# Task weights merged by 64-row products in the two row halves of the array

## The edit

A block's product is split by rows into two, of 64 rows (8 features) each. `spread` shrinks to 128 x 16 x 8: a product has 128 columns. The two products of a block go to different merging banks, and four blocks fill two banks. There are three merging banks, and one bank for the up products in place of two, which both halves of a tile use in turn. The up and down products are cut into pieces (eight and four per step) that stand between the bursts of merging. A move still takes 512 columns, in runs of 8 features in place of 16.

```diff
+MERGE_BANKS = 3
+ROW_TILES = 2
+TILE_ROWS = P // ROW_TILES
+TILE_SPREAD = SPREAD // ROW_TILES
...
-        merging = core.banks(stack, "ffn_merging", 2)
-        up_psum = core.banks(stack, "ffn_up_psum", HALVES)
+        merging = core.banks(stack, "ffn_merging", MERGE_BANKS)
+        up_psum = core.banks(stack, "ffn_up_psum", 1)
...
-                def merge_unit(n, blocks):
-                    if n >= 2:
+                def merge_units(n, blocks):
+                    if n + 1 >= MERGE_BANKS:
                         pe.wait_ge(merge_moved, n - 1)
                     for i, block_of in enumerate(blocks):
-                        last = nc.tensor.matmul(merging[:, n % 2, i * 2 * P:(i + 1) * 2 * P], block_of,
-                                                spread[:].rearrange("p b f -> p (b f)"), start=True, stop=True)
-                    last.then_inc(merge_done, 1)
+                        for r in range(ROW_TILES):
+                            rows = slice(r * TILE_ROWS, (r + 1) * TILE_ROWS)
+                            last = nc.tensor.matmul(merging[:, (n + r) % MERGE_BANKS, i * P:(i + 1) * P], block_of[rows],
+                                                    spread[rows].rearrange("p b f -> p (b f)"), start=True, stop=True)
+                            if i == len(blocks) - 1:
+                                last.then_inc(merge_done[r], 1)
...
                 for m in range(HIDDEN_TILES):
-                    if m < HIDDEN_TILES - 1:
-                        merge_first(m + 1)
-                    up(m)
-                    merge_second(m)
+                    for j in range(2):
+                        if m < HIDDEN_TILES - 1:
+                            merge_first(m + 1, j)
+                        if m > 0:
+                            down(m - 1, j)
+                    for j in range(2):
+                        if m < HIDDEN_TILES - 1:
+                            merge_first(m + 1, 2 + j)
+                        up(m, j)
+                    for j in range(2):
+                        merge_second(m, j)
+                        up(m, 2 + j)
                     if m > 0:
-                        down(m - 1)
-                down(HIDDEN_TILES - 1)
+                        down(m - 1, 2)
+                    merge_second(m, 2)
+                    if m > 0:
+                        down(m - 1, 3)
+                    up(m, 4)
+                    up(m, 5)
+                    merge_second(m, 3)
+                    up(m, 6)
+                    up(m, 7)
+                for j in range(4):
+                    down(HIDDEN_TILES - 1, j)
...
-                    for j in range(MERGE_UNITS):
-                        n = second_units(k) + j
-                        dve.wait_ge(merge_done, n + 1)
-                        d = 2 * SPREAD * j
-                        nc.vector.tensor_tensor(
-                            merged_2[k % 2][:, :, d:d + 2 * SPREAD].rearrange("p b (i f) -> p i b f", f=SPREAD),
-                            merging[:, n % 2, :].rearrange("p (i b f) -> p i b f", b=BATCH, f=SPREAD),
-                            base_2[:, k, d:d + 2 * SPREAD].rearrange("p (i f) -> p i f", f=SPREAD).unsqueeze(2)
-                            .to_broadcast([P, 2, BATCH, SPREAD]), ALU.add).then_inc(merge_moved, 1)
+                    for j in range(MERGE_UNITS // 2):
+                        d = 4 * SPREAD * j
+                        for r in range(ROW_TILES):
+                            n = second_units(k) + 2 * j + r
+                            part = slice(r * TILE_SPREAD, (r + 1) * TILE_SPREAD)
+                            dve.wait_ge(merge_done[r], n // ROW_TILES + 1)
+                            nc.vector.tensor_tensor(
+                                merged_2[k % 2][:, :, d:d + 4 * SPREAD].rearrange("p b (i f) -> p i b f", f=SPREAD)[:, :, :, part],
+                                merging[:, n % MERGE_BANKS, :].rearrange("p (i b f) -> p i b f", b=BATCH, f=TILE_SPREAD),
+                                base_2[:, k, d:d + 4 * SPREAD].rearrange("p (i f) -> p i f", f=SPREAD)[:, :, part]
+                                .unsqueeze(2).to_broadcast([P, 4, BATCH, TILE_SPREAD]), ALU.add).then_inc(merge_moved, 1)
```

More of the change, by code:

```diff
@@ L1581, in ffn_tiles @@
         ("gw2_wide", [P, CHUNKS, P]), ("gb2_wide", [P, 1]),
-        ("spread_mask", [P, SPREAD]), ("task_b1", [GATE_ROWS, HIDDEN]), ("task_b2", [GATE_ROWS, DIM]))}
+        ("spread_mask", [P, TILE_SPREAD]), ("task_b1", [GATE_ROWS, HIDDEN]), ("task_b2", [GATE_ROWS, DIM]))}
     return xn_t, gate_t, gate_tiles
@@ L1615, in merged_ffn_block @@
         gates_by_token = sb("gates_by_token", [GATE_ROWS, TOKENS])
-        spread = sb("spread", [P, BATCH, SPREAD])
+        spread = sb("spread", [P, BATCH, TILE_SPREAD])
         bias_1 = sb("bias_1", [P, HIDDEN_TILES, BATCH])
@@ L1634, in merged_ffn_block @@
         bias_1_ready = sem("bias_1_ready")
-        merge_done = sem("merge_done")
+        merge_done = [sem(f"merge_done{r}") for r in range(ROW_TILES)]
         merge_moved = sem("merge_moved")
@@ L1664, in _ @@
                 for m in range(HIDDEN_TILES - 2):
-                    sp.wait_ge(merge_done, first_units(m) + MERGE_UNITS)
+                    for r in range(ROW_TILES):
+                        sp.wait_ge(merge_done[r], (first_units(m) + MERGE_UNITS) // ROW_TILES)
                     load_1(m + 2)
-                    sp.wait_ge(merge_done, second_units(m) + MERGE_UNITS)
+                    for r in range(ROW_TILES):
+                        sp.wait_ge(merge_done[r], (second_units(m) + MERGE_UNITS) // ROW_TILES)
                     load_2(m + 2)
@@ L1681, in merge_first @@
-                def merge_first(m):
-                    if m > 0:
-                        pe.wait_ge(task_1_loaded[m % 2], 16 * ((m + 1) // 2))
-                    for j in range(MERGE_UNITS):
[L1685 to L1702, removed]
-                        last.then_inc(up_done, 1)
@@ new lines, in merge_first, with merge_second @@
+                def merge_first(m, j):
+                    if m > 0 and j == 0:
+                        pe.wait_ge(task_1_loaded[m % 2], 16 * ((m + 1) // 2))
+                    c, q = divmod(j, MERGE_UNITS // 4)
+                    merge_units(first_units(m) + 2 * j, [task_1[m % 2][:, c, 4 * q + i, :] for i in range(4)])
+                def merge_second(k, j):
+                    if j == 0:
+                        pe.wait_ge(task_2_loaded[k % 2], 16 * (k // 2 + 1))
+                    merge_units(second_units(k) + 2 * j, [task_2[k % 2][:, 4 * j + i, :] for i in range(4)])
@@ new lines, in up @@
+                def up(m, piece):
+                    half, quarter = divmod(piece, 4)
+                    if piece == 0:
+                        pe.wait_ge(merge_moved, first_units(m) + MERGE_UNITS)
+                    if quarter == 0 and HALVES * m + half > 0:
+                        pe.wait_ge(hidden_ready, HALVES * m + half)
+                    for i in (2 * quarter, 2 * quarter + 1):
+                        b = half * (BATCH // HALVES) + i
+                        for c in range(CHUNKS):
+                            last = nc.tensor.matmul(up_psum[:, 0, i * SEQ:(i + 1) * SEQ], merged_1[m % 2][:, c, b, :],
+                                                    xn_t[:, c, b * SEQ:(b + 1) * SEQ], start=c == 0, stop=c == CHUNKS - 1)
+                    if quarter == 3:
+                        last.then_inc(up_done, 1)
@@ L1709, in down @@
+                def down(k, piece):
+                    if piece == 0:
+                        pe.wait_ge(merge_moved, second_units(k) + MERGE_UNITS)
+                    if piece % 2 == 0:
+                        pe.wait_ge(hidden_ready, HALVES * k + piece // 2 + 1)
+                    for t in (2 * piece, 2 * piece + 1):
                         for j in range(2):
@@ L1713, in down @@
                                                     start=False, stop=k == HIDDEN_TILES - 1, skip_group_check=True)
-                        if k == HIDDEN_TILES - 1 and t % 2 == 1:
-                            last.then_inc(down_ready, 1)
-                    if k < HIDDEN_TILES - 1:
+                    if k == HIDDEN_TILES - 1:
+                        last.then_inc(down_ready, 1)
+                    elif piece == 3:
                         last.then_inc(down_step_done, 1)
@@ L1724, in _ @@
                 pe.wait_ge(spread_ready, 1)
-                merge_first(0)
+                for j in range(4):
+                    merge_first(0, j)
                 pe.wait_ge(gate_rows_ready, 1)
@@ L1749, in move_first @@
                         dve.wait_ge(up_done, HALVES * (m - 1))
-                    for j in range(MERGE_UNITS):
-                        c, q = divmod(j, MERGE_UNITS // 2)
-                        n = first_units(m) + j
-                        dve.wait_ge(merge_done, n + 1)
-                        f = 2 * SPREAD * q
-                        nc.vector.tensor_tensor(
```

(24 more changed lines are left out.)

## The computation

```
g = mean over tokens of (relu(x @ gate_w1.T + gate_b1) @ gate_w2.T + gate_b2)   # 16 x 8
mW1 = W1 + einsum('be,efh->bfh', g, TW1)      # 16 matrices of 1024 x 256
mW2 = W2 + einsum('be,ehf->bhf', g, TW2)      # 16 matrices of 256 x 1024
u   = gelu(einsum('bsh,bfh->bsf', x, mW1) + b1 + g @ Tb1)
out = einsum('bsf,bhf->bsh', u, mW2) + b2 + g @ Tb2
```

## Where the time went without the edit

| | |
|---|---|
| three timed runs | 2315.16, 2318.99, 2321.38 us |
| span of the profiled execution | 2315.8 us |
| TensorE busy | 2160.3 us, 93% of the span |
| VectorE busy | 1315.9 us, 57% |
| ScalarE busy | 997.4 us, 43% |
| merging products, from first to last | 1308.1 to 1516 us of the span |
| granted clock from 1330 to 1508 us | 1.00 |

### Profiler output for the unedited kernel

One profiled execution on the slowest core, in us unless ns is written; L12 is line 12 of the kernel. 1 busy time (PEld: TensorE's weight loads), 2 busy tenths in 40 slices (PEclk: granted clock), 3 DMA queues, 4 the chain that ended last, 5 costly groups with the idle time before them and its releaser, 6 DMA issues. The chain is left out here.

```text
span 2315.8 us, 39863 instructions
## 1 busy us (share of the span) xinstructions
PE 2160.3 (93%) x15922; PEld 1489.1 (64%) x15922; DVE 1315.9 (57%) x2298; ACT 997.4 (43%) x1870; POOL 332.9 (14%) x376
## 2 busy tenths in 40 slices
PE   7999999999999988999998999979999999887796
PEld 4777777777777764555555687745555545545795
DVE  4665566656665655555553444357777762766554
ACT  2555555555555552334332021125666664525121
POOL 3322222222222300000000000032000000000331
PEclk9999999999999998999999999989999999898798
DMA  8777777777777631000001212141121101114212
GB/s 243 171 170 181 175 177 165 178 174 164 166 176 176 157 83 35 12 6 6 6 1 50 85 73 76 53 112 20 29 36 25 36 13 40 40 19 168 106 51 78
DMA packets 103115, 216.18 MB, mean 93 GB/s; under 512 B 58626, under 2 KB 67979, under 8 KB 97556
## 3 DMA queue, kind: packets, MB, share of 16 engines
q1 hardware_dynamic: 99620, 204.79, 35.7%
q0 software_dynamic: 2208, 6.03, 0.8%
q10 hardware_dynamic: 1104, 2.82, 0.5%
HBM read 91.15 MB, written 15.20 MB: 46 GB/s over the span
## 5 line engine op out<-in xcount | busy, mean ns | idle before, releaser
L1182 DVE TENSOR_REDUCE L_xattn_maxima<-L_xattn_scores 128x1 f32<-128x1024 f32 (+1 forms) x256 | 253.7, 991 | 226.7 <-PE L_xattn_scores L1093 226.3
L1260 ACT ACTIVATE L_xattn_probs_t<-L_xattn_turned 128x1024 f32<-128x1024 f32 (+1 forms) x256 | 220.6, 862 | 331.8 <-PE L_xattn_turned L1105 331.8
L2113 DVE TENSOR_REDUCE shared_half_maxima<-shared_ring 128x1 f32<-128x578 f32 (+1 forms) x251 | 244.2, 990 | 88.1 <-PE shared_ring L2019 85.4
L2193 ACT ACTIVATE shared_exps<-shared_scores 128x512 f32<-128x512 f32 (+1 forms) x416 | 225.6, 594 | 123.1 <-PE shared_scores L2040 122.4
L1272 ACT ACTIVATE L_xattn_probs<-L_xattn_scores,L_xattn_maxima 128x1024 f32<-128x1024 f32 (+1 forms) x256 | 235.4, 924 | 36.5 <-DVE L_xattn_maxima L1185 36.5
L1105 PEld LDWEIGHTS L_xattn_turned<-ident,L_xattn_probs 128*128 128x128 f32 x1664 | 192.8, 141 | 74.0 <-issue 42.0
L1105 PE MATMUL L_xattn_turned<-ident,L_xattn_probs 128*128 128x128 f32 x1664 | 227.3, 275 | 7.7 <-ACT L_xattn_probs_t L1260 5.6
L1093 PE MATMUL L_xattn_scores<-L_xattn_k_stack,L_xattn_q_stack 128*128 128x512 f32 (+1 forms) x512 | 156.1, 386 | 18.2 <-ACT L_xattn_probs L1272 7.3
L2040 PE MATMUL shared_scores<-shared_q,shared_k 128*128 128x512 f32 (+1 forms) x416 | 154.7, 450 | 0.1
L2019 PE MATMUL shared_ring<-shared_k,shared_q 128*128 128x512 f32 x502 | 134.3, 366 | 11.3 <-DMA shared_q<-q_scratch 5.8
L694 POOL CAST cross_k_part<-L_xattn_k_part 128x400 fp32r<-128x400 f32 (+1 forms) x128 | 66.2, 517 | 488.1 <-DVE L_xattn_k_part L768 488.1
(11 more groups left out here) (410 smaller groups left out, 3536.0 us busy)
## 6 DMA issues: line engine op xcount, KB each, us to landing
L_xattn_k_stack<-cross_k_part SPq DMA_DIRECT2D x252, 200.2 KB, 4.2
L_xattn_k_stack<-L_xattn_k_part SPq DMA_DIRECT2D x252, 200.2 KB, 4.3
L_xattn_ctx<-in_ctx_t SPq DMA_DIRECT2D x8, 1602.0 KB, 8.1
ffn_task<-in_ffn_task SPq DMA_DIRECT2D x12, 1024.0 KB, 5.7
cross_ctx<-in_ctx_t SPq DMA_DIRECT2D x7, 1602.0 KB, 7.9
experts_w_in<-in_expert_in SPq DMA_DIRECT2D x8, 1024.0 KB, 10.8
shared_k<-k_scratch SPq DMA_DIRECT2D x64, 100.1 KB, 3.3
k_scratch<-L_xattn_shared_part SPq DMA_DIRECT2D x128, 32.0 KB, 1.7
```

What stands on the lines that cost most here:

```text
L1182: nc.vector.reduce_max(maxima[n % 2][:, half:half + 1], cols, axis=AX).then_inc(halves_maxed, 1)
L1260: nc.scalar.activation(probs_t[:, t:t + m, p * P:(p + 1) * P], turned_tiles[:, 0:m, :], ACT.Copy).then_inc(turned_moved, 1)
L2113: nc.vector.reduce_max(half_maxima[:, n, half:half + 1], found[:, 0:HALF_STARTS[half + 1] - HALF_STARTS[half]], axis=AX).then_inc(ring_max ...
L2193: nc.scalar.activation(exps[n % 2][0:m, h * BANK:(h + 1) * BANK], scores[0:m, h, :], ACT.Exp, scale=SCALE).then_inc(exps_done, 1)
```

## Timing with the edit

The edit saved 0.8% of the run time.

The changed kernel takes 2298.74 us (median, 2296.94 to 2301.52) against 2319.22 us of the kernel before in the same runs: a ratio of 0.992, with an interval from 0.9908 to 0.9932. It is faster by 18.6 us by the ratio and by 20.5 us by the medians, about half of the 38 us that were forecast.

What follows compares the result with a forecast made beforehand. The prediction took the matmul engine to bound the feed-forward stage. Steps falling from 26.0 to 21.1 us save 34 us over seven, the opening merging and last step about 4: 38 us, so 2281 us, 2258 to 2306 in 8 of 10 cases.

Steps and rivals of the forecast that it cites:

- the 38 us that were forecast: Whole kernel: 34 us from seven full steps plus about 4 from opening merging and last step, giving 2281 us.
- the matmul engine is the limit: Feed-forward stage: the matmul engine works almost without a gap while the vector engine waits; merging takes 15.1 of 26.0 us.
- 21.1 us had been forecast: Full feed-forward step after the change: 10.2 us merging with switching plus 10.9 us, 4.9 us less than before.
- products in different row halves hide each other's weight loads: Merging: overlapping neighbours halve a pair's 0.086 + 0.057 us to 0.07 us; without overlap, 0.143 us and about 2344 us.
- The burst of 64-row products in the alibi stage: Sign that such products can overlap: 64 loads of 64x64 take 1.04 us there, 0.016 us each.
- 1 us for switching: Each feed-forward step: 1 us added to merging for switching between bursts and pieces.
- not 9.2: Merging per feed-forward step after the change: 9.2 us for 128 pairs, before the added switching.
- Bank waits should vanish: Merging: 0.9 us pieces cover most of a 0.69 us move, ending the 0.3 us loss after every eight pairs.
- Seven full steps give 34 us, the opening merging and the last step about 4: Feed-forward stage: savings of 4.9 us per full step and about 4 us at the ends, 38 us, all on the path.

## Looking back

### Why the prediction held for the full steps and missed the sum

The cause of the missing gain: the matmul engine ran at half its clock through almost all of the opening and step 0. The granted clock of the profile was 0.50 (1.2 GHz) for 54.6 us, from 1311.5 to 1366.1, where the kernel before had 3.4 us, and opening and step 0 took 53.8 us in place of 37.1. (The opening is the merging for the first hidden tile, ahead of the small bias products of 9 rows and of step 0; "opening and step 0" counts the bias products between them. A burst is the merging of four blocks; a piece is what stands of the up or down products between two bursts.)

- That the matmul engine is the limit, and merging the part to cut: right. A step took 20.8 us after the change, 26.0 us before; 21.1 us had been forecast. From the start of step 1 to the end of the stage the time fell from 178.1 to 146.1 us, by 32.0 us. The forecast puts about 31 us there: six full steps of 4.9 us and about half of the 4 us for the two ends.
- That products in different row halves hide each other's weight loads: right as far as the loads go. The prediction took load and pass together to be halved, 0.07 us for a pair of load and 128-column pass. The pair cost 0.052 us; the prediction had put its 128 columns at 0.057 us, so nothing of a load is left to see, and the columns are paid in full. The burst of 64-row products in the alibi stage, which it took as its sign, had passes of 17 columns, so it could show hidden loads alone:

```profile
1977.17 1.14 PE L2325 MATMUL alibi_weighed<-alibi_v,alibi_probs_t 64*64 64x17 f32 x64 [1.15 <-ACT alibi_probs_t L2418]
```

- A run that kept the new order and the new banks but the old 128-row products took 2320.0 us, as long as the kernel before: without the halves there is no gain. That the loads are hidden because neighbours lie in different halves was not tested: no run had 64-row neighbours in the same half.
- "1 us for switching": too low. Pieces took 1.01 us (down) and 1.04 us (up), against 0.90 and 0.91 us for as many products in an unbroken row, and a burst of 0.83 us of pairs took 1.09 us. A step of 20.8 us, less 6.7 us for 128 pairs and 10.9 for up and down, leaves about 3.3 us. The cheaper pairs made up for it (6.7 us, not 9.2), so the step came out right by two errors that cancel. The Trainium skill, "TensorEngine Tiling (Array Packing)", Key Properties, says that a change of the tiling mode drains the engine; the trace has a cost of 0.1 to 0.26 us at each change, but not what it consists of. With the old 128-row products in the new order a burst and an up piece took 2.67 us where their pairs in unbroken rows come to 2.5, so a part of this cost is there without 64-row products.
- "Bank waits should vanish": only where a piece stands between the bursts. In the opening and at the start of step 0 none does, and the engine waits 0.78 us for the moves after each faster burst (0.97 us on its weight loads, where 0.3 us was waited before). In step 0 there is a new wait as well: with one up bank, and no down products yet, the fifth up piece waits for the gelu of the first half and its table load, 1.16 us in the changed kernel and 2.09 us in two runs in which the clock was up.
- The step that failed: "Seven full steps give 34 us, the opening merging and the last step about 4". Seven steps merge both weights, 0 to 6, so this takes 4.9 us off step 0 and about 2 off the opening, with an engine that works at the same speed as before. They were 16.7 us slower, because of the clock. It fell to 0.50 early in the second burst of the opening and came back only with the first down products of step 1.

That 2298.74 us still lies between 2258 and 2306 is owed to the width of that range; no term of the sum stood for the clock.

What shows that the clock did it, and not the waits that go with it: with full-array products (128 rows, 256 columns) put into the gaps of the opening the clock stayed at 1.00 there, and the stretch to the end of the bias products took 13.1 us in place of 20.0, with more work in it. With eight such products ahead of step 0 the clock rose, held until the 2.09 us wait for the gelu, and fell; with that wait closed as well, by an early load of the gelu table and two more such products, it held, and step 0 took 19.3 us in place of 33.8, the kernel 2291.2 us although 6.6 us of useless work ahead of step 0 are in it. The two stretches together are 21.4 us, so the changed products at the full clock throughout would give about 2277 us (an estimate, 2298.7 less 21.4, which no run reached). With the 128-row products put back in the opening and the first merging of step 0 alone, the kernel took 2288.3 us.

The waits of the opening account for the smaller part, 6.9 us of the 21.4. With them filled, the clock fell at the end of the bias products instead, and step 0 still took 33.8 us. It had fallen there before the change too, but then 128-row merging products followed, and it was back after 3.4 us. The change put 64-row bursts and up pieces in their place, which hold a clock that is up but did not bring it back in the 33.8 us of step 0. In each run that kept the clock up there, full-array work stood in place of the wait, so whether it was the standing still or the want of such work that let it fall is not told apart.

Of the Trainium skill, "TensorE: Matmul & The Clock Gate" (A second HAM failure mode: psum-queue depth-cycling) describes a case like the opening: an engine that cycles through PSUM banks pauses briefly between groups of matmuls, and its clock goes up and down. The trace agrees as far as the fall, with 0.78 us waits between 1.16 us bursts ahead of it; the clock then did not go up and down but stayed at 0.50. At the start of step 0 two such waits did no harm to a clock that was up.

What stays open is the bias stretch. The clock fell in or right behind the products with 9 rows in every trace in which it was up until then, before the change too. Extra full-array products between them did not prevent it, and the kernel that had extra products in the opening, between the bias products and in the wait of step 0 took 2305.1 us, with executions from 2294 to 2307 us.

### What to carry to other kernels

Products in which each half of the rows feeds columns of its own, as with gates on a diagonal, can be cut in two halves that alternate: here one pair of 128 rows and 256 columns (0.20 us) became two of 64 rows and 128 columns (0.10 us together). But work out the start of a stage by itself: the pieces that fill the steady state do not exist there yet, and the products that brought the clock back before may be gone. The price was not the waits (0.78 us each) but the clock, about 21 us. Look at the granted clock by stretch, before and after. Of the runs here, leaving the old full-array products where the pipeline fills gave the lowest time (2288.3 us), with no useless work added.

### What the runs showed of the hardware that was not expected

A stream without gaps did not bring the clock back. In step 0 of the changed kernel 64-row products of 128 columns and 128-row products of 64 columns left it at 0.50, though the engine had no gap from 1335.07 to 1352.77, 17.7 us. In this stage every rise came within or just behind full-row products of 256 columns: the old merging products, the extra ones, or the down products (from 1365.16 in the changed kernel, some 0.9 us ahead of the rise). The same mix that did not raise the clock held it for 13.5 us once it was up (1333.82 to 1347.30 with the wait of step 0 closed).

Two row halves did not save columns. In a burst, pairs of 128 columns took 0.052 us each at 1.00 and 0.106 us each at 0.50 ((1.78 - 0.19) / 15, the loads of a burst of sixteen in the opening). Down products in an unbroken row took 0.056 us for 128 columns at 1.00 (0.90 us for eight passes of 256). So the columns went one after the other, and what the halves hid was the loads alone.
